# Layer 2 regrouped: x times W1, Wq and Wv before U, queries from U h times (W2 Wq) with centred weights, scaled on eviction

## The diff under test

Centring (x minus its row mean) is put into the weights: Wq, Wv and W1 are multiplied by I - 1/256 (WCA, WCB), and W2 and b2 are multiplied by the centred Wq and Wv (W2U, B2U), in the first block. Still in the first block, after layer 1's last product, x is transposed before its layer norm is applied and multiplied by W1 and the head sums (XW1U), Wq (XWQU) and Wv (XWVU); ScalarE scales each tile by the row's inverse root as it evicts it. The second block then has U times (x W1) with b1 already in PSUM, ReLU, U times h, and from that both the layer-2 output (with W2) and the queries (with W2 Wq), added onto values that VectorE has put into PSUM. The layer-2 norm is applied to the queries when they are evicted, to the values likewise, and to x by GpSimd. The column counts of the last chain steps change. The core of the diff:

```diff
-SWAP_COLS = 2300
-SIGN_COLS = 9100
+SWAP_COLS = 1400
+SIGN_COLS = 4900
+OUT_COLS = 300
...
                 mean(first, half_at)
-                root(first, 2 * n + 1)
-                mean(second, half_at + 1)
+                if n == 0:
+                    root(first, 2 * n + 1)
+                    mean(second, half_at + 1)
+                else:
+                    mean(second, half_at + 1)
+                    root(first, 2 * n + 1)
+                    pool.wait_ge(S.filled, XTU + 1)
...
+            pe.wait_ge(S.centre_made, 2)
+            pe.wait_ge(S.w23_in, 16 * L23_DMAS)
+            for unit, w in ((WCA, slice(Q_AT, W_END)), (WCB, slice(0, HIDDEN))):
+                out = slot(unit)
+                for c in range(2):
+                    for kc in range(2):
+                        last = mm(out[:, c, 0:w.stop - w.start], CENTRE[:, (kc + c) % 2, :], E.W[:, kc, w],
+                                  start=(kc == 0), stop=(kc == 1))
+                if unit == WCA:
+                    last.then_inc(S.filled, 1)
+            for c in range(2):
+                last = mm(out[:, c, P:2 * P], E.W2[:, c * P:(c + 1) * P], ident[:, :], start=True, stop=True)
+            last.then_inc(S.filled, 1)
...
+            for unit, left_side in ((W2U, lambda kc: W2T[:, kc, :]),
+                                    (B2U, lambda kc: E.b2_col[:, kc:kc + 1].to_broadcast([P, P]))):
+                out = slot(unit)
+                if unit == W2U:
+                    pe.wait_ge(S.emptied, WCB + 1)
+                    pe.wait_ge(S.wa_sb, 1)
+                for kc in range(2):
+                    mm(out[:, 0, :], left_side(kc), E.W[:, kc, Q_AT:W_END], start=(kc == 0), stop=(kc == 1))
+                for kc in range(2):
+                    last = mm(out[:, 1, 0:HEADS], left_side(kc), E.W[:, kc, A_AT:Q_AT], start=(kc == 0), stop=(kc == 1))
+                last.then_inc(S.filled, 1)
...
+            for h in range(2):
+                out = slot(XTU + h)
+                pe.wait_ge(S.emptied, X2 + h + 1)
+                for t in range(HALF):
+                    for c in range(2):
+                        last = mm(out[:, c, t * P:(t + 1) * P], X[:, 4 * h + t, c * P:(c + 1) * P], ident[:, :],
+                                  start=True, stop=True)
+                last.then_inc(S.filled, 1)
+
+            def times(out, h, t, w):
+
+                for kc in range(2):
+                    last = mm(out, XT[:, kc, (4 * h + t) * P:(4 * h + t + 1) * P], w[:, kc, :], start=(kc == 0),
+                              stop=(kc == 1))
+                return last
+
+            for h in range(2):
+                out = slot(XW1U + h)
+                pe.wait_ge(S.emptied, XTU + h + 1)
+                for t in range(HALF):
+                    at = t % 2 * Q_AT
+                    last = times(out[:, t // 2, at:at + Q_AT], h, t, E.W[:, :, 0:Q_AT])
+                last.then_inc(S.filled, 1)
+            for unit, at in ((XWQU, Q_AT), (XWVU, V_AT)):
+                for h in range(2):
+                    out = slot(unit + h)
+                    for t in range(HALF):
+                        last = times(out[:, t // 2, (t % 2) * D:(t % 2 + 1) * D], h, t, E.W[:, :, at:at + D])
+                    last.then_inc(S.filled, 1)
+            for u in range(3):
+                open_for_seed(HID + u, S.opened if u == 0 else S.opened_late)
...
             norm_sums(X2, 2)
+            norm_sums(X2 + 1, 3)
+            empty(XTU, XT[:, :, 0:HN], ACT.Copy)
             norm_squares(2)
-            norm_sums(X2 + 1, 3)
+            empty(XTU + 1, XT[:, :, HN:GT], ACT.Copy)
             norm_squares(3)
-            norm_scale(3)
+
+            def scaled(unit, out, h):
+
+                if h == 0:
+                    act.wait_ge(S.norm_sb[0], 2)
+                else:
+                    act.wait_ge(S.scale_sb, 2)
+                act.wait_ge(S.filled, unit + 1)
+                for t in range(HALF):
+                    last = a(out[:, 4 * h + t, :], by_tiles(unit)[:, t, :], ACT.Copy, scale=rstd[:, 4 * h + t:4 * h + t + 1])
+                return last
+
+            for h in range(2):
+                if h == 0:
+                    act.wait_ge(S.norm_sb[0], 2)
+                else:
+                    act.wait_ge(S.scale_sb, 2)
+                act.wait_ge(S.filled, XW1U + h + 1)
+                for t in range(4 * h, 4 * h + 4):
+                    at = t % 2 * Q_AT
+                    a(XW1[:, t, :], banks(XW1U + h)[:, t % HALF // 2, at:at + HIDDEN], ACT.Copy, scale=rstd[:, t:t + 1])
+                a(E.XWa[:, 4 * h:4 * h + 4, :].rearrange("p (b t) h -> p b t h", b=2),
+                  banks(XW1U + h)[:, :, 0:2 * Q_AT].rearrange("p b (t n) -> p b t n", n=Q_AT)[:, :, :, A_AT:Q_AT],
+                  ACT.Copy).then_inc(S.emptied, 1)
+            for unit, out in ((XWQU, XWQ), (XWVU, XWV)):
+                for h in range(2):
+                    scaled(unit + h, out, h).then_inc(S.emptied, 1)
+                if unit == XWQU:
+                    norm_scale(3)
+            act.wait_ge(S.opened, SEEDS.index(HID) + 1)
+            a(banks(HID).rearrange("p b (t n) -> p (b t) n", n=HIDDEN),
+              E.b1[:, :].rearrange("p (o n) -> p o n", o=1).to_broadcast([P, TILES, HIDDEN]), ACT.Copy)
...
+            for t in range(TILES):
+                pool.wait_ge(raw_sb, t // HALF + 1)
+                g.tensor_scalar(XR[:, t, :], XR[:, t, :], mv[:, t, 0:1], rstd[:, t:t + 1], ALU.subtract, ALU.mult)\
+                    .then_inc(norm_sb, 1)
+            pool.wait_ge(sums_sb, 1)
+            g.tensor_scalar(b2v[:, :], b2c[:, D:2 * D], sums[:, 0:1], None, ALU.mult).then_inc(xv_sb, 1)
+            pool.wait_ge(xv_sb, 1)
+            g.tensor_tensor(XWV[:, :, :], XWV[:, :, :],
+                            b2v[:, :].rearrange("p (o d) -> p o d", o=1).to_broadcast([P, TILES, D]), ALU.add)\
+                .then_inc(xv_sb, 1)
...
+            def open_banks(first):
+
+                any_16 = ident[:, :].bitcast(BF16)
                 for c in range(2):
+                    last = mm(ps[:, first + c, :], any_16[:, 0:P], any_16[:, 0:1].to_broadcast([P, BANK]),
+                              start=True, stop=False)
+                last.then_inc(opened, 1)
+
+            def add_to(bank, h, weights, done):
+
+                for t in range(HALF):
+                    last = mm(ps[:, bank + t // 2, (t % 2) * D:(t % 2 + 1) * D],
+                              UHT[:, (4 * h + t) * P:(4 * h + t + 1) * P], weights, start=False, stop=(t % 2 == 1))
+                    if t % 2:
+                        last.then_inc(done, 1)
+
+            for h in range(2):
+                mm(ps[:, HID_BANKS[0] + h, :], bdu[:, :], XW1[:, 4 * h:4 * h + 4, :], start=False, stop=True)\
+                    .then_inc(hid_ps, 1)
             for h in range(2):
                 pe.wait_ge(hid_sb, h + 1)
                 for t in range(HALF):
+                    last = mm(ps[:, HID_BANKS[1] + h, t * P:(t + 1) * P], HID[:, 4 * h + t, :], bdut[:, :],
+                              start=True, stop=True)
+                last.then_inc(uh_ps, 1)
+            open_banks(X3_BANKS[1])
+            pe.wait_ge(uh_sb, 1)
+            pe.wait_ge(x3_seeded, 1)
+            add_to(X3_BANKS[0], 0, W2[:, :], x3_ps)
+            pe.wait_ge(uh_sb, 2)
+            open_banks(Q_BANKS[1])
+            pe.wait_ge(q_seeded, 1)
+            add_to(Q_BANKS[0], 0, W2c[:, 0:D], q_ps)
+            pe.wait_ge(x3_seeded, 2)
+            add_to(X3_BANKS[1], 1, W2[:, :], x3_ps)
+            pe.wait_ge(q_seeded, 2)
+            add_to(Q_BANKS[1], 1, W2c[:, 0:D], q_ps)
+
+            def linear(t, bank):
+
+                out = ps[:, bank + t % HALF // 2, (t % 2) * D:(t % 2 + 1) * D]
+                mm(out, ident[:, :], XWV[:, t, :], start=True, stop=False)
+                return mm(out, UHT[:, t * P:(t + 1) * P], W2c[:, D:2 * D], start=False, stop=True)
+
+            def shares():
+
+                pe.wait_ge(raw_sb, 1)
+                pe.wait_ge(var_ready, 1)
+                for t in range(TILES):
+                    last = mm(ps[:, 5, t * HEADS:(t + 1) * HEADS], UHT[:, t * P:(t + 1) * P], W2c[:, 2 * D:],
+                              start=True, stop=True)
                 last.then_inc(aq_ps, 1)
 
...
+                    if b == 1:
+                        pe.wait_ge(raw_sb, 2)
+                        pe.wait_ge(var_ready, 2)
+                    pe.wait_ge(ql_sb, (4, 4, 8, 8)[b])
...
+            pe.wait_ge(xv_sb, 2)
             for t in range(HALF):
-                last = linear(t, 0, 1)
+                last = linear(t, 0)
...
-                a(FT[:, :, h * HN:(h + 1) * HN], ps[:, 4 * h:4 * h + 2, :], ACT.Copy).then_inc(ux_sb, 1)
-            for h in range(2):
                 act.wait_ge(hid_ps, h + 1)
...
+                a(HID[:, 4 * h:4 * h + 4, :], ps[:, HID_BANKS[0] + h, :].rearrange("p (t n) -> p t n", n=HIDDEN), ACT.Relu)\
+                    .then_inc(hid_sb, 1)
```

(124 more changed lines are left out.)

172 lines of the change are left out of this document (69 added, 103 removed).

## What the kernel has to compute

```python
x = _layernorm(x + _L1_gnn_ref(...))          # layer 1
# layer 2: features = x, A = adj
_, U = jnp.linalg.eigh(L_norm)                # of adj alone, 64 x 64
agg = jnp.einsum('mn,bnd->bmd', U.T, features)
h = jax.nn.relu(agg @ W1 + b1)                # 256 -> 128
out = h @ W2 + b2                             # 128 -> 256
x = _layernorm(x + jnp.einsum('nm,bmd->bnd', U, out))
# layer 3: H = x, 4 heads, 512 edges
Xq = (H @ W_lin.T).reshape(bt, n, h, dh)
Xv = (H @ W_val.T).reshape(bt, n, h, dh)
e = jnp.einsum('behd,hd->beh', jax.nn.leaky_relu(Xq[:, src] + Xq[:, dst], 0.2), a)
e = e + jnp.log(A0[src, dst] + EPS)[None, :, None]
...                                           # softmax over the edges of one source, sum of attn * Xv[:, dst]
x = _layernorm(x + Y @ W_outT)
```

## The kernel as it stood

| what | value |
|---|---|
| median of 3 executions | 531.41 us (530.24 to 543.67) |
| profiled execution, its own time | 528.41 us |
| its span, slowest core | 526.6 us (cores 523.1 to 526.6) |
| TensorE matmul busy | 471.4 us, 90% |
| VectorE busy | 418.3 us, 79% |
| ScalarE, GpSimd busy | 171.0 us, 155.6 us |
| granted TensorE clock, mean of the core | 0.949 |

### Its profile

How to read it: one execution, slowest core, us unless ns; L and a number is a source line. 1 busy time by engine, 2 the same in 40 slices (tenths; PEclk the granted TensorE clock), 3 DMA queues, 4 the chain that set the end, 5 groups by cost and what they waited for, 6 DMA issues and landing times. The chain is left out here.

```text
span 526.6 us, 8293 instructions; the slowest of 8 cores (523.1 to 526.6 us)
## 1 busy us (share of the span) xinstructions
PE 471.4 (90%) x2143; PEld 342.2 (65%) x2143; DVE 418.3 (79%) x2954; ACT 171.0 (32%) x359; POOL 155.6 (30%) x237
## 2 busy tenths in 40 slices
PE   3998999999999799999798999999940598998995
PEld 2677878889899577776565544448810556776573
DVE  4887988888788668778799697999998426595995
ACT  1445542315222223213733311110161012573345
POOL 2428442425333323134434200000030101300994
PEclk9999999999999799999999699999985598999998
DMA  6999000000000000000000000000000000600002
GB/s 166 312 332 287 3 0 2 1 2 2 1 2 2 1 1 2 1 2 1 2 0 2 0 1 1 1 0 1 2 1 0 11 1 0 120 1 1 0 1 81
DMA packets 12239, 17.67 MB, mean 34 GB/s; under 512 B 2848, under 2 KB 9376, under 8 KB 12192
## 3 DMA queue, kind: packets, MB, share of 16 engines
q1 hardware_dynamic: 8784, 14.51, 8.6%
q0 software_dynamic: 1664, 1.57, 1.6%
q10 hardware_dynamic: 1744, 1.07, 0.9%
HBM read 14.52 MB, written 1.05 MB: 30 GB/s over the span
## 5 line engine op out<-in xcount | busy, mean ns | idle before, releaser
L502 PE MATMUL ps_a<-arena,lstm_weights 128*128 128x256 f32 (+2 forms) x792 | 165.3, 362 | 3.5 <-POOL arena L406 3.4
L502 PEld LDWEIGHTS ps_a<-arena,lstm_weights 128*128 128x128 f32 x792 | 134.8, 192 | 18.6 <-POOL arena L406 3.8
L810 ACT ACTIVATE arena<-ps_a,w_bias 128x256 f32<-128x256 f32 (+2 forms) x126 | 46.8, 450 | 100.6 <-PE ps_a L502 100.6
L502 PE MATMUL ps_a<-arena,w 128*128 128x512 f32 x128 | 59.0, 620 | 0.0
L502 PEld LDWEIGHTS ps_a<-arena,w 128*128 128x128 f32 x128 | 25.0, 199 | 31.5 <-issue 30.0
L999 DVE TENSOR_SCALAR ps_a<-ps_a 128x1 int32<-128x1 int32 x62 | 10.4, 167 | 40.5 <-PE ps_a L460 40.2
L735 ACT ACTIVATE arena<-ps_a 128x1024 f32<-128x1024 f32 x18 | 18.4, 1023 | 69.2 <-PE ps_a L502 69.2
L1162 DVE RECIPROCAL rc<-pivot 128x24 f32<-128x24 f32 x124 | 37.6, 303 | 0.0
L395 POOL TENSOR_TENSOR arena<-arena 128x256 f32<-128x256 f32 (+2 forms) x18 | 11.6, 643 | 84.5 <-ACT arena L810 84.4
L460 PE MATMUL ps_a<-M_and_identity 63*128 63x128 f32 (+61 forms) x124 | 30.6, 327 | 4.7 <-ACT w_rowsum L778 2.5
L460 PEld LDWEIGHTS ps_a<-M_and_identity 63*128 63x128 f32 (+61 forms) x124 | 18.5, 187 | 24.3 <-DVE M_and_identity L1053 12.6
(11 more groups left out here) (425 smaller groups left out, 1008.4 us busy)
## 6 DMA issues: line engine op xcount, KB each, us to landing
lstm_weights<-in_WihT SPq DMA_DIRECT2D x4, 1024.0 KB, 12.9
lstm_weights<-in_WhhT SPq DMA_DIRECT2D x3, 1024.0 KB, 20.0
w<-in_L_W SPq DMA_DIRECT2D x1, 2048.0 KB, 23.7
w<-in_L_W SPq DMA_DIRECT2D x1, 1024.0 KB, 23.9
out<-lstm_weights SPq DMA_DIRECT2D x4, 256.0 KB, 2.3
x<-in_x ACTq DMA_DIRECT2D x2, 256.0 KB, 4.2
x<-in_x SPq DMA_DIRECT2D x2, 256.0 KB, 6.2
w_g<-in_Wg ACTq DMA_DIRECT2D x2, 256.0 KB, 7.9
```

Of the source, the lines that this page charges most:

```text
L502: ins = nc.tensor.matmul(out, lhsT, rhs, **flags)
L810: return a(GATE[:, (LSTM + u) % SLOTS, q, 0:n], gate_ps(LSTM + u, q, n), func, bias=bias[:, b:b + 1])
```

## On the chip

The kernel now needs 0.81% less time.

| | before | after |
|---|---|---|
| median of 6 executions | 531.67 us | 526.83 us |
| profiled execution, its own time | 528.41 us | 528.18 us |
| its span, slowest core | 526.6 us | 526.4 us |
| its span, median of the 8 cores | 525.1 us | 522.8 us |
| TensorE busy | 471.4 us, 90% | 494.1 us, 94% |

The ratio after to before is 0.9919, with a 95% interval of 0.9897 to 0.9941: faster by 0.8%, 4.3 us where the prediction had about 14. Its time is outside the predicted range of 511 to 523 us.

What follows compares the result with a forecast made beforehand. The prediction took TensorE to be full until layer 1 ends, then waiting for VectorE's eigenvector chain. With the first pair matmul at 433.5 for 447.0, 13.5 to 14.5 us off and up to 1 us back gave 517 us, range 511 to 523.

Steps and rivals of the forecast that it cites:

- TensorE idles for the eigenvector chain behind layer 1, and work that needs no U can fill it: Between layer 1 and the second block, TensorE works 3.0 of 27.6 us; x Wq, x Wv, transposes and x W1 move in.
- The overlap is not free: the added products push the boundary of the two blocks back, by 7 us: At the start of the second block: added TensorE work moves it from 415.6 to about 422.5 us.
- Centring and W2 times W cost 8.3 us inside layer 1: Inside layer 1, where TensorE has no slack: about 5,000 added matmul columns take 8.3 us.
- 11 us from the second block to the first pair product: From the second block's start through ReLU, layer-2 output, queries, variance and power: first pair matmul at 433.5 for 447.0 us.
- The score stage, from the first pair product to the last score product, costs no more than before: In the score stage: slow ramp-up costs no more than the 5.3 us of second-half queries and head sums there before.
- Up to 1 us back in the split evictions of the values: In the split evictions of the values: up to 1 us of the gain is lost again.
- a way to no gain: Extra columns and evictions end at 428, not 422, and pairs wait for second-half statistics and query DMAs: 526 us.

## Looking back

### Why the prediction was wrong

The main cause of the small gain: TensorE had no slack in layer 1, and what the change put there cost 12.8 us, most of the 15.5 us that it saved behind layer 1 (medians over the 8 cores of a profiled execution). 8.8 us of it are, by the trace, the added products themselves. The other 4.0 us are 2.4 us more of waiting, all of it in one wait of 3.1 us for head sums from ScalarE ahead of W2 times (Wq Wv), and 1.6 us more of half clock (3.4 us more behind that wait, and less than before behind the sort product ahead of it). With these products moved behind layer 1's second mixing, where the sums had long been made (and the next chain step served 1,500 columns later, so that it is not waited for), nothing left out, the stage took 132.1 us for 136.9, 4.8 us less, and was within 1.2 us on all cores, where it had spread by 5.9. That the wait and the clock behind it are the cause, and not the place of the products or the count of columns, a pair of kernels shows: the same move with ScalarE's head sums moved back as well had a wait of 4.1 us and took 139.0 us.

Point by point:

- *TensorE idles for the eigenvector chain behind layer 1, and work that needs no U can fill it.* Right. TensorE was busy 25.0 of 26.6 us there, at the full clock, for 3.0 of 27.6.
- *The overlap is not free: the added products push the boundary of the two blocks back, by 7 us.* Right in kind and, counted from the end of layer 1, in amount. The prediction's terms give 422.5 - 388.0 - 8.3 = 26.2 us from layer 1's end to the second block; measured 26.6. By the clock of the program it came 11.8 us later and not 7, since layer 1 took 12.8 us more. That TensorE's products set this boundary and not the chain was shown: serving the chain sooner (2,200 columns of products less ahead of its first late step) left it at 27.1 us, and leaving three quarters of x times Wv out brought it to 23.0; both together to 22.1.
- *Centring and W2 times W cost 8.3 us inside layer 1.* This is the step that failed most. As matmul columns it was right (8.8 us at full clock), as time it was 12.8. The prediction priced the columns and overlooked that the new products wait for operands that other engines must make: weights evicted, weighted on GpSimd, then eight head sums on ScalarE. The weighted rows were ready at 272.0 us; the program has the sums behind the evictions of layer 1's first products, so ScalarE, idle for 2.4 us at a time before that, made them from 291.2 to 293.2 us. On core 3 of the kernel after:

```profile
270.70 1.31 POOL L472 TENSOR_TENSOR lstm_weights<-b_W_Wa_Wq_Wv,b_a_row 128x512 f32<-128x512 f32 x1 [7.12 <-ACT b_W_Wa_Wq_Wv L836]
...
290.31 1.02 ACT L836 ACTIVATE lstm_weights<-ps 128x1024 f32<-128x1024 f32 x1 [2.41 <-PE ps L548]
291.23 0.25 ACT L948 ACTIVATE lstm_weights<-lstm_weights 128x64 f32<-128x64 f32 x1
...
293.05 0.19 ACT L948 ACTIVATION_READ_ACCUMULATOR lstm_weights<-lstm_weights 128x1 f32 x1
```

TensorE waited 3.1 us for them, and the stage lost 5.3 us to the clock for 3.7 in the median and 8.9 us on the slowest core. The sums alone put ahead of those evictions, with the products left in place, was not tried.
- *11 us from the second block to the first pair product.* Measured 12.4 to 14.0, 13.2 in the median. Of the difference 1.0 us is the power on GpSimd (L1664), 2.0 us for 1.0 in the kernel before; on the four cores where the half clock reached the first products of the block another 1.6 came on top (the first took 2.97 us on core 0, 1.96 on core 3).
- *The score stage, from the first pair product to the last score product, costs no more than before.* It took 33.3 us for 30.4, although 5.3 us of queries and head sums for the second half had left it; the head sums of both halves, 2.5 us on core 3, came in behind the first pair product. The first half's pairs are ready sooner, but the second half's queries are evicted behind a ReLU that itself waits for the second pair. With those evictions put ahead of it, the stage took 31.0 us, 2.2 us less, at a clock of 0.89. The rest goes beside a granted clock over this stage of 0.85 on six cores and 0.80 on two, for 1.00 before. What that clock costs was not tried by itself, but the six cores took 33.3 us and the two 34.6, so 0.05 of it went with 1.3 us. Of the 2.2 us that the earlier evictions saved about half came back as a longer last stage (50.8 us for 49.7).
- *Up to 1 us back in the split evictions of the values.* Measured 0.3.

Added up in these terms, the prediction had 6.9 us for layer 1 and the boundary (422.5 for 415.6) and -20.4 for the way to the first pair (11 for 31.4), -13.5 us; measured are 12.8 - 1.0 - 18.2 + 2.9 + 0.3 = -3.2 us, near the measured 4.3 of the slowest core. Of the 10.3 us between the two sums, 4.5 are layer 1, 2.9 the score stage, 2.2 the way to the first pair, and the rest the boundary and the last stage.

The prediction named a way to no gain, with 526 us: the extra work ends at 428 us and the pair stage waits for the second half. Much of that came, and the time was 526.8 us: the boundary came 11.8 us later, which on its scale is 427.4 us, and the score stage waited for the second half's queries. But the extra work was as long as priced, and what made it late, the wait and the clock in layer 1, the prediction did not name; that the two times agree is in part luck.

Left open are 2.4 us ahead of the end of the sort (263.1 us for 260.7): cores differ by 5 to 9 us there in every kernel, and the other variants' medians lay between 261.1 and 262.9. The clock has a part in it: from the first chain product to the end of the sort the half clock cost 4.9 us in the median before and 6.6 after.

How wait and clock combine here: in the kernel before, TensorE waited 2.4 us for the chain inside layer 1 on two cores, until 290.0 us on core 7 and until 294.5 on core 2. From 288 to 318 us core 7 had a clock of 0.83, and it was the slowest (526.6 us); core 2 had 1.00, like the cores without the wait:

```profile
core 2: us, PE busy (x) PEld busy (x) DVE busy (x) ACT busy (x) POOL busy (x), PEclk, DMA share, GB/s
288.00:318.00 30.00, 27.57 (x107) 15.44 (x106) 28.66 (x162) 8.11 (x8) 9.25 (x12) 1.00 0.00 1
core 7: us, PE busy (x) PEld busy (x) DVE busy (x) ACT busy (x) POOL busy (x), PEclk, DMA share, GB/s
288.00:318.00 30.00, 27.99 (x69) 13.69 (x70) 25.84 (x147) 6.07 (x6) 5.35 (x5) 0.83 0.00 0
```

The kernel after has a wait of 3.1 us on every core. The Trainium skill describes it in "TensorE: Matmul & The Clock Gate", Part 1: the array's clock runs at half unless recent activity keeps it full, and the monitor runs freely beside the program. By that, equal waits may cost cores unequally, and the trace agrees: the same 3.1 us wait left clocks of 0.94, 0.89 and 0.77 in that window.

### What to carry to other kernels

Before moving work into an idle stretch, ask separately what the preparation costs where it stands: in a stretch without slack, its columns are the lower bound, and every new operand that another engine must make adds a wait. Put such products behind the point where the operand has long been made, and read the trace for waits of the moved products before judging the move. With 8 cores and the slowest as the metric, compare stage lengths on all cores, since one wait can cost each core another amount. Look also whether the engine that makes the operand stood idle earlier, as ScalarE did here; making the operand sooner may serve as well as moving the products, though no run here tried it.

### What the runs showed of the hardware

- Behind a wait of TensorE of 3.1 us, the same on all 8 cores of one execution, the half clock cost 1.7, 3.4 or 6.8 us. With the moved products, and no wait over 0.9 us in the middle of the stage, it cost nothing there on any core; what the stage still lost to the clock, 1.9 to 4.1 us, was all in its first 12 us. A wait of 2.4 us was followed by 5.1 us of such loss on one core and by none on another.
- GpSimd's power over 128 x 4 took 2.0 us where it began beside a VectorE instruction with two operands in SBUF (L1987, 437.68 us) and 1.0 us beside a ReLU with one operand in PSUM, on all 8 cores; in the kernel before, beside statistics read from PSUM, it took 1.0 us. The rows of core 3:

```profile
437.68 1.29 DVE L1987 SCALAR_TENSOR_TENSOR ps<-b_b_times_W,b_row_sums_of_U,lstm_weights 128x1024 f32<-128x1024 f32 x1
...
437.85 2.00 POOL L1664 TENSOR_TENSOR b_rstd<-b_var,b_mhalf 128x4 f32<-128x4 f32 x1 [4.64 <-DVE b_var L1999]
...
444.66 1.01 POOL L1664 TENSOR_TENSOR b_rstd<-b_var,b_mhalf 128x4 f32<-128x4 f32 x1 [4.81 <-DVE b_var L1999]
```

The Trainium skill, "GPSIMD Engine Reference", section 1, says that GpSimd shares its SBUF interfaces with VectorE and contends with instructions of two SBUF inputs. The two durations agree with that; no run took the VectorE instruction away.
